# Sorting the feature columns: a bitonic network over 16 pairs of graphs in place of rounds of eight maxima

### What does this kernel compute?

```python
vals = jnp.where(valid[..., None], x[:, None, :, :], big)
sv = jnp.sort(vals, axis=2)
m = valid.sum(-1)
...
agg = jnp.zeros_like(x)
for tau, wt in zip(TAUS, QWEIGHTS):
    pos = jnp.clip(tau * (mf - 1.0), 0.0)
    lo = jnp.floor(pos).astype(jnp.int32)
    hi = jnp.ceil(pos).astype(jnp.int32)
    frac = (pos - lo.astype(x.dtype))[..., None]
    q = gather(lo) * (1.0 - frac) + gather(hi) * frac
    agg = agg + wt * q
```

### What does the change do?

DVE sorts by a bitonic network: 28 merges, each of which compares elements at one distance by a `max` and a `min` over 16 pairs of graphs at once, so in two halves. While the merged size is under 128, a merge is four instructions of 512 elements for each partition (the two directions apart); at 128 it is two of 1024. The columns are transposed straight from the features, four pairs at a time, with no staging copy, and stay in one tile for all pairs. GpSimd splits four pairs in an instruction (five instructions of 512 elements, eight rounds) beside the sort; its two fills come behind that, and ScalarE's identity columns behind the copies of all columns. The gaps are taken for each half, over the columns' own tile, transposed from there without a staging copy, and written to a tile of their own instead of S.

```diff
-    TURNS = PAIRS // 2
+    HALVES = 2
+    PART = PAIRS // HALVES
+    FOUR = PAIRS // 4
...
+        xcol = sb("xcol", [P, PAIRS, P], F32)
+        even, odd = sb("even", [P, PART, P], F32), sb("odd", [P, PART, P], F32)
+        xparts = sb("xparts", [P, 2, 3, 4, P], BF16)
...
+        gap = xcol
+        gapT = sb("gapT", [P, PAIRS, P], F32)
...
+        MERGES = [(size, dist) for size in (2, 4, 8, 16, 32, 64, 128) for dist in (64, 32, 16, 8, 4, 2, 1) if dist < size]
+        COMPARES = [4 if size < P else 2 for size, _ in MERGES]
+        PER = sum(COMPARES) + 2
...
         @block.scalar
         def _(act):
+            for n in range(FOUR):
+                act.wait_ge(turned, n + 1)
+                act.copy(xcol[:, 4 * n:4 * n + 4], colp[:, n % 2]).then_inc(xkept, 1)
...
-            act.wait_ge(split, 7)
-
-            def turn(j, p):
-                act.wait_ge(gturned, j + 1)
-                act.mul(gapT[:, bass.ds(4 * j, 4)], gapp[:, p], 0.125).then_inc(gkept, 1)
-            rounds(act, PAIRS // 4, turn)
+            for n in range(FOUR):
+                act.wait_ge(gturned, n + 1)
+                act.mul(gapT[:, 4 * n:4 * n + 4], gapp[:, n % 2], 0.125).then_inc(gkept, 1)
 
         @block.gpsimd
         def _(gp):
-            gp.memset(t.qmoving[0:32], 0.0).then_inc(set_gp, 1)
-            gp.memset(t.qstill[:], -1.0).then_inc(set_gp, 1)
             gp.memset(nil[:], 0.0).then_inc(set_gp, 1)
...
+                link(gp.tensor_tensor(out=xparts[:, q, 0], in0=x, in1=nil[:], op=ALU.add))
+                link(gp.tensor_tensor(out=xrest[:], in0=x, in1=xparts[:, q, 0], op=ALU.subtract))
                 link(gp.tensor_tensor(out=xparts[:, q, 1], in0=xrest[:], in1=nil[:], op=ALU.add))
                 link(gp.tensor_tensor(out=xrest[:], in0=xrest[:], in1=xparts[:, q, 1], op=ALU.subtract))
                 link(gp.tensor_tensor(out=xparts[:, q, 2], in0=xrest[:], in1=nil[:], op=ALU.add))
-            turns(gp, body)
-            gp.wait_ge(split, 2)
-
-            def turn(j, p):
-                at_least(gp, gturned, j - 1)
-                gp.tensor_copy(gstage[:, p], gap[:, bass.ds(4 * j, 4)]).then_inc(gstaged, 1)
-            for j in range(PAIRS // 4):
-                turn(j, j % 2)
+            gp.memset(t.qstill[:], -1.0).then_inc(set_gp, 1)
+            gp.memset(t.qmoving[0:32], 0.0).then_inc(set_gp, 1)
...
         @block.vector
         def _(dve):
-                for r in range(16):
-
-                    settle()
-                    for p in range(2):
-                        count(dve.max(top[:, p, 8 * r:8 * r + 8], rest[:, p]))
-                    if r < 15:
-                        settle()
-                        for p in range(2):
-                            count(dve.match_replace(rest[:, p], top[:, p, 8 * r:8 * r + 8], rest[:, p], LOW))
...
+            for h in range(HALVES):
+                pairs = slice(PART * h, PART * h + PART)
+                dve.wait_ge(xkept, FOUR // HALVES * (h + 1))
+                done, src = PER * h, xcol[:, pairs]
+                for n, (size, dist) in enumerate(MERGES):
+                    dst = S[:, pairs, 1:P + 1] if n == len(MERGES) - 1 else (even, odd)[n % 2][:]
+                    if size < P:
+                        cut = lambda v: v.rearrange("p a n -> p (a n)").rearrange("p (x d s t j) -> p d t x s j", d=2, s=size // (2 * dist), t=2, j=dist)
+                    else:
+                        cut = lambda v: v.rearrange("p a (s t j) -> p t a s j", s=P // (2 * dist), t=2, j=dist).unsqueeze(1)
+                    a, b = cut(src), cut(dst)
+                    if n:
+                        dve.wait_ge(work, done)
+                    for d in range(2 if size < P else 1):
+                        for k, op in enumerate((ALU.max, ALU.min)):
+                            dve.tensor_tensor(out=b[:, d, k ^ d], in0=a[:, d, 0], in1=a[:, d, 1], op=op).then_inc(work, 1)
+                            done += 1
+                    src = dst
+                dve.wait_ge(work, done)
+
+                dve.wait_ge(xsplit, XPER * FOUR // HALVES * (h + 1))
+                dve.tensor_tensor(out=gap[:, pairs, 1:P], in0=S[:, pairs, 2:P + 1], in1=S[:, pairs, 1:P], op=ALU.subtract).then_inc(work, 1)
+                dve.tensor_copy(gap[:, pairs, 0], S[:, pairs, 1]).then_inc(work, 1)
```

More of the change, by code:

```diff
@@ L819, in sort_columns @@
 def sort_columns(nc, t):
-    TURNS = PAIRS // 2
-    LOW = -3.0e38
+    HALVES = 2
+    PART = PAIRS // HALVES
+    FOUR = PAIRS // 4
     with ExitStack() as ctx:
@@ L835, in sort_columns @@
+        xparts = sb("xparts", [P, 2, 3, 4, P], BF16)
+        xrest = sb("xrest", [P, 4, P], F32)
+        nil = sb("nil", [P, 4, P], F32)
         S = sb("S", [P, PAIRS, P + 1], F32)
-        gap = sb("gap", [P, PAIRS, P], F32)
         resid = sb("resid", [P, PAIRS, P], F32)
-        gstage = sb("gstage", [P, 2, 4, P], F32)
-        colp = pb("colp", [P, 2, 512], F32)
+        gap = xcol
+        gapT = sb("gapT", [P, PAIRS, P], F32)
+        colp = pb("colp", [P, 2, 4, P], F32)
         gapp = pb("gapp", [P, 2, 4, P], F32)
-        gapT = S[:].rearrange("p a q -> p (a q)")[:, 0:PAIRS * P].rearrange("p (a q) -> p a q", q=P)
@@ L842, in sort_columns @@
-        staged, turned, xkept, xsplit, set_, set_gp, work, gstaged, gturned, gkept, split = (
-            sem(n) for n in ("staged", "turned", "xkept", "xsplit", "set", "set_gp", "work", "gstaged", "gturned", "gkept", "split"))
+        turned, xkept, xsplit, set_, set_gp, topped, work, gturned, gkept, split = (
+            sem(n) for n in ("turned", "xkept", "xsplit", "set", "set_gp", "topped", "work", "gturned", "gkept", "split"))
         parts_out = [sem(f"parts_out{p}") for p in range(2)]
-        PER = 2 + 16 * 2 + 15 * 2 + 31 + 2
@@ L846, in sort_columns @@
-        XPER = 5
-        known = lambda v: isinstance(v, int)
+        XPER, PARTS_OUT = 5, 16 * 6
         block = ctx.enter_context(nc.Block())
[L850 to L856, removed]
+        MERGES = [(size, dist) for size in (2, 4, 8, 16, 32, 64, 128) for dist in (64, 32, 16, 8, 4, 2, 1) if dist < size]
+        COMPARES = [4 if size < P else 2 for size, _ in MERGES]
@@ L858, in _ @@
+        PER = sum(COMPARES) + 2
         @block.sync
         def _(sp):
-            def body(i, q):
-                sp.wait_ge(xsplit, XPER * (i + 1))
+            for n in range(FOUR):
+                sp.wait_ge(xsplit, XPER * (n + 1))
                 for p in range(2):
[L863 to L866, removed]
@@ L867, in _ @@
-            turns(sp, body)
+                    for s in range(3):
+                        sp.dma_start(t.x_rows[8 * n + p:8 * n + 8:2, s].rearrange("a c k -> c a k"),
+                                     xparts[C * p:C * p + C, n % 2, s]).then_inc(parts_out[n % 2], 16)
             for q in range(2):
-                sp.wait_ge(parts_out[q], 16 * 4 * (TURNS // 2))
+                sp.wait_ge(parts_out[q], PARTS_OUT * (FOUR // 2))
         @block.scalar
         def _(act):
+            for n in range(FOUR):
+                act.wait_ge(turned, n + 1)
+                act.copy(xcol[:, 4 * n:4 * n + 4], colp[:, n % 2]).then_inc(xkept, 1)
@@ L892, in _ @@
-            turns(act, body)
-            act.wait_ge(split, 7)
-            def turn(j, p):
-                act.wait_ge(gturned, j + 1)
-                act.mul(gapT[:, bass.ds(4 * j, 4)], gapp[:, p], 0.125).then_inc(gkept, 1)
-            rounds(act, PAIRS // 4, turn)
+            for n in range(FOUR):
+                act.wait_ge(gturned, n + 1)
+                act.mul(gapT[:, 4 * n:4 * n + 4], gapp[:, n % 2], 0.125).then_inc(gkept, 1)
         @block.gpsimd
         def _(gp):
-            gp.memset(t.qmoving[0:32], 0.0).then_inc(set_gp, 1)
@@ L903, in _ @@
-            gp.memset(t.qstill[:], -1.0).then_inc(set_gp, 1)
             gp.memset(nil[:], 0.0).then_inc(set_gp, 1)
[L905 to L913, removed]
+            gp.wait_ge(set_gp, 1)
@@ L914, in body @@
+            for n in range(FOUR):
+                link = chain(gp, xsplit, XPER * n)
+                q, x = n % 2, xcol[:, 4 * n:4 * n + 4]
+                gp.wait_ge(xkept, n + 1)
+                if n >= 2:
+                    gp.wait_ge(parts_out[q], PARTS_OUT * (n // 2))
+                link(gp.tensor_tensor(out=xparts[:, q, 0], in0=x, in1=nil[:], op=ALU.add))
+                link(gp.tensor_tensor(out=xrest[:], in0=x, in1=xparts[:, q, 0], op=ALU.subtract))
                 link(gp.tensor_tensor(out=xparts[:, q, 1], in0=xrest[:], in1=nil[:], op=ALU.add))
@@ L926, in _ @@
         @block.tensor
         def _(pe):
[L928 to L940, removed]
+            for n in range(FOUR):
+                at_least(pe, xkept, n - 1)
+                for a in range(4):
+                    pair = 2 * (4 * n + a)
+                    last = pe.transpose(colp[:, n % 2, a], t.xs[:, pair:pair + 2].rearrange("k g c -> k (g c)"), t.eye[:])
+                last.then_inc(turned, 1)
@@ L941, in turn @@
```

(26 more changed lines are left out.)

### What does the profiler show before the change?

The page is one execution under the profiler, slowest core; times in us unless marked ns, Lnnn a source line. Parts: engine busy times, 40 slices in busy tenths (PEclk is TensorE's granted clock), DMA queues, the critical chain, the costliest instruction groups (busy, mean ns, idle before and its releaser), DMA issues. The chain is left out here.

```text
span 3724.4 us, 104297 instructions
## 1 busy us (share of the span) xinstructions
PE 2678.7 (72%) x39008; PEld 1870.5 (50%) x39008; DVE 2828.7 (76%) x4112; ACT 2170.2 (58%) x2510; POOL 384.1 (10%) x452
## 2 busy tenths in 40 slices
PE   5667999999999976510001888888888888886564
PEld 2334666666666654410000666666666666665231
DVE  9666999999999923648887877777878777786335
ACT  5676888888888810040000877777777777773111
POOL 5000111111111120222111000000000000001000
PEclk8888999999999955555555887877878778787676
DMA  4685444444444310000000000000000000001000
GB/s 125 181 211 133 98 98 98 98 98 97 98 97 97 88 69 2 0 0 13 11 9 4 7 5 5 5 4 5 5 5 4 5 4 5 4 5 47 5 0 23
DMA packets 365764, 173.84 MB, mean 47 GB/s; under 512 B 313073, under 2 KB 354866, under 8 KB 365106
## 3 DMA queue, kind: packets, MB, share of 16 engines
q1 hardware_dynamic: 365714, 173.17, 18.6%
HBM read 72.31 MB, written 42.99 MB: 31 GB/s over the span
## 5 line engine op out<-in xcount | busy, mean ns | idle before, releaser
L490 DVE TENSOR_SCALAR cmps<-bank 128x1024 bf16<-128x1024 f32 x768 | 940.6, 1225 | 82.9 <-PE bank L534 43.0
L534 PE MATMUL bank<-home,still 128*128 128x512 bf16 x3072 | 915.3, 379 | 23.8 <-DMA home<-u_rows 22.5
L472 ACT ACTIVATE cmps<-bank 128x1024 bf16<-128x1024 f32 x768 | 787.3, 1025 | 200.5 <-PE bank L534 200.1
L1093 DVE TENSOR_TENSOR q_clips<-q_clips,q_apart 128x4096 bf16<-128x4096 bf16 x256 | 586.0, 2289 | 250.1 <-ACT q_clips L1061 249.8
L1061 ACT CAST q_clips<-q_cnt 128x1024 bf16<-128x1024 f32 x512 | 524.3, 1024 | 310.8 <-PE q_cnt L1148 310.2
L510 PEld LDWEIGHTS red<-one_v,cmps 128*128 128x128 bf16 x12288 | 527.2, 96 | 352.2 <-issue 1.4
L1056 ACT ACTIVATE q_above<-q_diff,q_tiny 128x1024 bf16<-128x1024 f32 x512 | 582.5, 1138 | 28.3 <-PE q_diff L1133 28.3
L1161 PEld LDWEIGHTS q_aggp<-gaps,q_clips 128*128 128x128 bf16 x16384 | 517.0, 100 | 160.1 <-issue 95.0
L510 PE MATMUL red<-one_v,cmps 128*128 128x4 bf16 x12288 | 526.3, 165 | 0.6 <-DVE cmps L490 0.3
L1161 PE MATMUL q_aggp<-gaps,q_clips 128*128 (+1 forms) x16384 | 512.3, 166 | 2.7 <-DVE q_clips L1099 2.6
L1099 DVE TENSOR_SCALAR q_clips<-q_clips 128x6144 bf16<-128x6144 bf16 x256 | 448.8, 1753 | 0.0
(11 more groups left out here) (254 smaller groups left out, 2771.5 us busy)
## 6 DMA issues: line engine op xcount, KB each, us to landing
still<-away SPq DMA_DIRECT2D x128, 384.0 KB
still<-v_rows SPq DMA_DIRECT2D x128, 144.0 KB
weights<-wstage SPq DMA_DIRECT2D x16, 768.0 KB, 6.0
one_v<-weights SPq DMA_DIRECT2D x64, 192.0 KB, 2.8
u_rows<-ustage SPq DMA_DIRECT2D x16, 576.0 KB, 5.3
v_rows<-vstage SPq DMA_DIRECT2D x16, 576.0 KB, 7.2
home<-u_rows SPq DMA_DIRECT2D x256, 36.0 KB
home<-in_adjT SPq DMA_DIRECT2D x2, 4096.0 KB, 16.3
```

What stands on the lines that cost most here:

```text
L472: act.activation(cmps[:, n % CMPS].rearrange("p l (h j) -> p h l j", h=2), bank[:, n % RING], ACT.Sign).then_inc(signed, 1)
L490: dve.tensor_scalar(cmps[:, n % CMPS].rearrange("p l (h j) -> p h l j", h=2), bank[:, n % RING], 0.0, None, ALU.is_gt).then_inc(compared, 1)
L534: last = pe.matmul(bank[:, n % RING, half], still[0:DEPTH[half], p, half, n], moving[0:DEPTH[half], half, c, :, b], start=True, stop=True)
L1093: dve.tensor_tensor(out=group[:, 0:3:2], in0=centre, in1=apart[:, p].unsqueeze(2).broadcast_to([P, 2, 16, P]), op=ALU.add).then_inc(shifte ...
```

### How long did it take before?

| | |
|---|---|
| time, median of 3 | 3728.84 us (3727.59 to 3734.69) |
| profiled execution, its own time | 3726.9 us |
| span in the profile | 3724.4 us |
| granted TensorE clock, mean | 0.793 |
| DVE busy in the span | 2828.7 us (76%) |
| PE busy in the span | 2678.7 us (72%) |
| sort stage: first instruction of DVE | 1629.54 us |
| sort stage: first instruction of DVE on sorted data (L963) | 1673.24 us |

### What happened to the run time?

New time over old: 0.9515, so faster.

| | before | after |
|---|---|---|
| time, median | 3729.36 us (3727.59 to 3734.69) | 3548.96 us (3547.02 to 3553.03) |
| span in the profile | 3724.4 us | 3551.2 us |
| sort stage, DVE's first instruction to its first of the quantile stage | 1629.54 to 2036.02: 406.5 us | 1632.90 to 1859.09: 226.2 us |
| quantile stage to the end of the span | 1688.4 us | 1692.1 us |

The ratio is 0.9515, with a 95% interval of 0.9499 to 0.9532: the kernel is 180.4 us faster. The sort stage alone is 180.3 us shorter, so the whole gain lies there. The two spans differ by less, 173.2 us, as the stretches ahead of the stage and behind it came out 3.4 and 3.7 us longer in the execution profiled after; the kernel before itself varied by 7 us from execution to execution.

What follows compares the result with a forecast made beforehand. DVE was taken to bound the sort stage. Savings of 308 + 43 + 12 + 4 less 140 and 7 gave about 220 us; less 45 for GpSimd, 175 us, so 3555 us, range 3515 to 3605.

Steps and rivals of the forecast that it cites:

- 16 turns of `max` and `match_replace` gone: Sort stage before: 127 DVE instructions a turn, about 19.2 us; 16 turns, 308 us, saved.
- DVE's wait ahead of the first turn gone: Ahead of the sort: DVE waits some 43 us while ScalarE writes the identity columns first; this wait is saved.
- wait for the transposed gaps gone: Behind the sort: gaps kept only once S is split; an estimated 12 us of waiting for six remaining rounds of transposes.
- GpSimd's gap copies beside the split of S gone, and the like: End of the sort stage: gaps and splits stay, a few us shorter; 4 us in the sum.
- 56 merges without contention: New sort: 56 merges of 2048 elements replace the turns, about 2.5 us each, partly overlapped; 140 us given back.
- GpSimd beside the merges: New sort: forty 512-element GpSimd instructions make 50 us, of which DVE was expected to lose about 45.
- start of the new stage: Start of the new sort: sixteen transposes and their copies cost about 7 us.
- DVE sets the stage's length, and nothing behind it gives the gain back: Sort stage: DVE sets its length, the three savings lie on the path, and the quantile stage should keep its pace.
- A merge of 2048 elements takes about 2.5 us: New sort: four or two instructions a merge, at about 1.04 us per 1000 elements and 0.15 us besides, partly overlapped.
- The forecast's way to end slower: New sort: small-distance merges at a third of the rate, fills blocking DVE: merges 420 us, kernel about 3850; slower 0.03.

### Why was the prediction right?

The total was 3555 us and 3548.96 us were measured: a saving of 175 us against 180. The main cause was named: DVE's work on the sort became shorter. The merges together take 140 us without contention in place of 314 us of `max` and `match_replace` rounds; 41 us came besides from no longer waiting for ScalarE's identity columns, and about 38 us were lost to GpSimd's instructions on the columns, which run beside the first half's merges. Term by term, in us (minus: given back):

| term | predicted | measured | read from |
|---|---|---|---|
| 16 turns of `max` and `match_replace` gone | +308 | +313.8 | 1673.2 to 1987.0 before |
| DVE's wait ahead of the first turn gone | +43 | +43.7 | 1629.5 to 1673.2 before |
| wait for the transposed gaps gone | +12 | +7.0 | 2008.7 to 2015.7 before |
| GpSimd's gap copies beside the split of S gone, and the like | +4 | +1.2 | the rest of the stage's end |
| 56 merges without contention | -140 | -139.9 | 42 at 2.533, 14 at 2.395 us |
| the first merge of each half slower | none | -3.2 | 4.14 against 2.533 us, twice |
| GpSimd beside the merges | -45 | -37.8 | first ten merges of the first half, 64.8 us, against the same ten of the second, 26.9 us |
| start of the new stage | -7 | -4.4 | 1632.9 to 1637.3 after |
| sum, by the stage's two lengths | +175 | +180.3 | 406.5 to 226.2 us |

- **DVE sets the stage's length, and nothing behind it gives the gain back.** Right. The stage became 180.3 us shorter and the median 180.4 us; the quantile stage and what follows took 1688.4 us before and 1692.1 us after.
- **The wait ahead of the turns is on the path.** Right. With the identity columns put back ahead of the columns' copies the sort stage grew from 226.2 to 267.2 us, and the time from 0.9515 to 0.9627 of the kernel before.
- **A merge of 2048 elements takes about 2.5 us.** Right: 2.533 and 2.395 us from start to start. The rate came from instructions of other stages, with contiguous operands; all but the first merge of each half, which reads and writes every fourth word, keep it. The forecast's way to end slower, strided merges at a third of the rate and fills that block DVE as well, did not come about: the first merges took 1.6 times the time of the others, and beside GpSimd's 13.74 us fill a merge took 2.50 us as without it.
- **GpSimd takes about 45 us back.** Right in mechanism, 7 us too high. It was read from one pair of instructions in the graph convolution, 0.73 us lost of 0.86 us overlap, and carried to 50 us of GpSimd work. Only 38 of the 40 instructions ran beside merges, and each cost about 1.0 us, not 1.1. With those instructions cut to one element, the transfers and ScalarE's writes still there, the first half's merges behind its first took 2.50 us each like the second half's and the stage was 38.0 us shorter: that GpSimd's instructions are the cause is shown. That it is their reads is argued, from the fill that only writes and costs nothing.
- **The missed step: the wait for the gaps.** In the kernel before, DVE waits at the end of the stage until ScalarE has written the transposed gaps. The prediction put that at 12 us for six rounds of transposes; ScalarE wrote all eight rounds in 6.8 us (2008.74 to 2015.57), DVE waited 7.0 us. With the small gains beside it the end of the old stage was worth about 8 us and not 16.
- **The other mis-sized terms.** The turns took 6 us more than one 20 us window said: 2032 instructions in 313.8 us, 154 ns each, against 132 in 20 us. The start took 4.4 us instead of 7, since copies and transposes overlap. The slower first merges, 3.2 us, were not in the sum. The misses partly cancel: the terms are off by some 27 us in all, the total by 5, so that it came this close is in part luck.

The Trainium skill, SBUF — State Buffer, § Who interferes with whom, says that a VectorE instruction with two SBUF inputs contends with a GpSimd instruction that reads SBUF, and not with one that only writes it. The trace agrees on both: a merge takes 6.42 us beside the reading instructions and 2.50 us beside the 13.74 us fill. `max`, with its one input, took 0.28 to 0.29 us beside GpSimd's instructions and away from them. The Trainium skill, SBUF — State Buffer, § Summary: rules for kernel authors, says of this pairing that the second one to issue fully blocks until the first finishes. Here that is not quite so: one DVE and one GpSimd instruction pass in turn in 1.61 us (6.42 / 4), while apart they take 0.63 us and 1.16 to 1.27 us, so 0.2 to 0.3 us of the pair overlap; the measurement decides.

### What carries over to other kernels?

Price a data-parallel network by elements: here 1.04 ns for each element of a partition, 0.07 us for each instruction and 0.12 us for each merge (an estimate from the lengths of merges over 8 and over 16 pairs), so that batching 16 pairs instead of 8 was worth 20 us. Before moving such work to two-input instructions on VectorE, look at what GpSimd reads at the same time: each of its 512-element instructions cost VectorE about 1 us, which `max` and `match_replace` had not felt. And look ahead of a stage's first useful instruction: a quarter of this gain (41 of 180 us) came from the order of writes on another engine.

### What did the runs show of the hardware that was not expected?

- The loss to GpSimd's two-input instructions goes by their number and not by the length of VectorE's: about 1.0 us each beside VectorE instructions of 512 elements, and the same beside 256, with merges over 8 pairs. GpSimd's own instructions grow from 1.16 and 1.27 us to 1.48 and 1.59 us, beside 256 elements to 1.21 and 1.32 us.
- It can be GpSimd that loses. In the kernel before, four GpSimd copies of 512 elements beside VectorE's split of S took 14.85 us together, against 0.61 us each while VectorE was idle. VectorE's subtractions of 4096 elements took 4.71 us there and its casts, with one input, 2.58 us; in the changed kernel, with GpSimd idle, they take 4.43 and 2.29 us. So not all VectorE work of one input is spared.
- The first merge of a half takes 4.11 us against 2.50 us, with GpSimd idle. It alone steps four words (16 bytes) from element to element on every operand; a later merge at distance 1 takes every second word and runs at full rate. The Trainium skill, SBUF — State Buffer, § Door 1: The DMA port swizzle, says that SBUF has lines of 16 bytes and that full rate needs at least two accesses to a line. The trace agrees with it: one word of each line took 1.03 us for each instruction, two words 0.63 us. TensorE's transposes at the same time are not needed for it: with the identity columns written first, the first merge's last instruction came behind the transposes and took no less than 1.07 us. No run changed the stride alone, so that it is the stride stays argued.
